# Moving the slot clearings into the second stage and the first half's expert choice ahead of later statistics and normalisation

### Which function is being tuned?

```python
def ffn(h):                                    # 4,096 tokens, 14 experts, hidden size 256
    x = h.reshape(-1, 128)
    logits = x @ router_w
    assignments = jnp.argmax(logits, axis=-1)
    weights = softmax(logits)[token, assignments]
    hid = gelu(x @ w1[assignments] + b1[assignments])
    return (hid @ w2[assignments] + b2[assignments]) * weights

x = x + 0.5 * ffn(layernorm(x))
x = x + attention(layernorm(x))                # 16 heads of 8, rotary positions
x = x + 0.5 * ffn(layernorm(x))
```

### What was edited?

The two DMAs that clear the slots are issued by SyncE at the head of the second stage, ahead of the expert weights, no longer at the end of setup. VectorE waits in setup for its own clearing of the source tile. In the second stage VectorE normalises batches 0 and 1 directly one after the other, takes the statistics of batch 2, and then chooses and places the first half; the statistics of batch 3 and the normalisation of batches 2 and 3 follow behind. The last batch's root moves on GpSimd behind the first four scatters.

```diff
@@ setup_stage
                 sp.dma_start(m.x[:, b, :, :], x[b, :, :].rearrange("(i p) d -> p i d", p=P)).then_inc(m.x_loaded[b], 16)
-            sp.wait_ge(zeros_set, 1)
-
-            for h in range(2):
-                sp.dma_start(m.slots_in[h].rearrange("n p d -> p n d"), m.zeros[:, :].unsqueeze(1).to_broadcast([P, HB, D]))\
-                    .then_inc(m.slots_cleared, 16)
@@
             dve.memset(m.ones[:, :], 1.0).then_inc(ones_set, 1)
+            dve.wait_ge(zeros_set, 1)
             dve.wait_ge(ones_set, 1)
@@ ffn_stage, SyncE
         def _(sp):
+            if attention:
+
+                for h in range(2):
+                    sp.dma_start(m.slots_in[h].rearrange("n p d -> p n d"), m.zeros[:, :].unsqueeze(1).to_broadcast([P, HB, D]))\
+                        .then_inc(m.slots_cleared, 16)
             sp.dma_start(m.wx[:, :, W1:W1 + F], w1.rearrange("e p f -> p e f")).then_inc(w_loaded, 16)
@@ ffn_stage, GpSimd
             if attention:
-                for b in range(B):
+                for b in range(B - 1):
                     layer_norm_roots(pool, m, rt, b)
 
             pool.wait_ge(m.slots_cleared, 32)
             for c in range(rt.CHUNKS):
                 rt.scatter(pool, c)
-                if c == 0 and not attention:
+                if c == 0:
                     layer_norm_roots(pool, m, rt, B - 1)
@@ ffn_stage, VectorE
                 stats(0)
                 stats(1)
-                for b in range(2):
-                    rt.normalise(dve, b)
-                    stats(b + 2)
-                rt.normalise(dve, 2)
-                rt.normalise(dve, 3)
+                rt.normalise(dve, 0)
+                rt.normalise(dve, 1)
+                stats(2)
                 rt.choose(dve, 0, rt.CHUNKS // 2)
                 rt.divide(dve, 0)
                 rt.place(dve, 0)
+                stats(3)
+                rt.normalise(dve, 2)
+                rt.normalise(dve, 3)
             else:
```

### Where does the old version spend its time?

How to read it: one execution, slowest core, us unless ns; L and a number is a source line. 1 busy time by engine, 2 the same in 40 slices (tenths; PEclk the granted TensorE clock), 3 DMA queues, 4 the chain that set the end, 5 groups by cost and what they waited for, 6 DMA issues and landing times. The chain is left out here.

```text
span 1103.8 us, 16514 instructions
## 1 busy us (share of the span) xinstructions
PE 967.4 (88%) x5702; PEld 444.9 (40%) x5702; DVE 883.7 (80%) x1836; ACT 681.7 (62%) x1507; POOL 209.6 (19%) x274
## 2 busy tenths in 40 slices
PE   2559857799999999999999999999999998965980
PEld 2559834212333333333333333333333334444980
DVE  5737768899989989899999998998999984555672
ACT  1147636504777777777777777777777775733860
POOL 2471567600000000000000000000000000137155
PEclk9999968757999999999999999999999999986995
DMA  9934414931102012010110220201202000054544
GB/s 301 217 123 122 133 34 148 266 133 45 34 12 45 2 45 45 1 45 24 23 45 2 44 44 2 46 8 38 45 1 46 2 1 3 1 150 127 153 138 115
DMA packets 96780, 77.63 MB, mean 70 GB/s; under 512 B 14505, under 2 KB 79045, under 8 KB 96709
## 3 DMA queue, kind: packets, MB, share of 16 engines
q1 hardware_dynamic: 92613, 68.32, 23.3%
q0 software_dynamic: 4096, 8.40, 2.5%
HBM read 43.96 MB, written 31.06 MB: 68 GB/s over the span
## 5 line engine op out<-in xcount | busy, mean ns | idle before, releaser
L1105 DVE TENSOR_REDUCE half_maxima<-turn 128x1 f32<-128x512 f32 x1024 | 626.4, 681 | 64.2 <-PE turn L1064 64.2
L1230 ACT ACTIVATE shared<-scores 128x512 f32<-128x512 f32 x1004 | 512.0, 602 | 215.6 <-PE scores L1155 214.6
L1064 PE MATMUL turn<-k_stacks,q_stacks 96*128 96x512 bf16 x1024 | 388.7, 400 | 8.7 <-DMA k_stacks<-k_parts 6.4
L1155 PE MATMUL scores<-q_stacks,k_stacks 99*128 99x512 bf16 x1004 | 359.7, 380 | 2.0 <-ACT shared L1230 1.0
L1064 PEld LDWEIGHTS turn<-k_stacks,q_stacks 96*128 96x128 bf16 x1024 | 100.0, 98 | 251.6 <-DVE half_maxima L1105 154.5
L1155 PEld LDWEIGHTS scores<-q_stacks,k_stacks 99*128 99x128 bf16 x1004 | 97.6, 97 | 130.0 <-ACT shared L1230 73.4
L1169 PE MATMUL av<-shared,v_group 128*32 128x512 f32 x1024 | 123.1, 598 | 0.0
L1169 PE MATMUL av<-shared,rope_tables 128*32 128x512 f32 x1024 | 123.1, 598 | 0.0
L1332 POOL TENSOR_TENSOR maxima_negated<-zeros,maxima 128x32 f32<-128x32 f32 x16 | 4.0, 253 | 476.2 <-DVE maxima L1089 476.2
L384 POOL DMA_INDIRECT attn_tokens<-slots_out,slot_indices x64 | 63.9, 998 | 76.9 <-DMA slots_out<-scratch 53.8
L267 POOL DMA_INDIRECT slots_in<-attn_tokens,slot_indices x64 | 64.2, 1003 | 64.9 <-DVE slot_indices L338 46.1
(11 more groups left out here) (154 smaller groups left out, 765.4 us busy)
## 6 DMA issues: line engine op xcount, KB each, us to landing
q_stacks<-q_parts SPq DMA_DIRECT2D x16, 576.0 KB
k_stacks<-k_parts SPq DMA_DIRECT2D x48, 192.0 KB
scratch<-slots_in SPq DMA_DIRECT2D x20, 384.0 KB, 3.8
slots_out<-scratch SPq DMA_DIRECT2D x20, 384.0 KB, 2.6
q_parts<-shared SPq DMA_DIRECT2D x18, 256.0 KB, 4.2
q_parts<-attn_tokens SPq DMA_DIRECT2D x18, 256.0 KB, 5.4
slots_in<-zeros SPq DMA_DIRECT2D x2, 1920.0 KB, 13.0
shared<-in_L_ffn_w_dram SPq DMA_DIRECT2D x2, 1792.0 KB, 11.0
```

The source lines that it names most:

```text
L1064: last = pe.matmul(out, m.qs[0:SHIFT, uu, h, qt * P:(qt + 1) * P], m.ks[0:SHIFT, uu, h, c * HALF:(c + 1) * HALF], start=True, stop=True)
L1105: dve.tensor_reduce(m.half_maxima[:, uu % 2, j % NC, j // NC:j // NC + 1], src, AX.X, ALU.max)\
L1155: pe.matmul(bank[:, :], m.ks[0:KROWS, u, h, s * P:(s + 1) * P], m.qs[0:KROWS, u, h, c * HALF:(c + 1) * HALF], start=True, stop=True).then_ ...
L1230: act.activation(m.probs[:, s % 2, h, c * HALF:(c + 1) * HALF], bank[:, :], ACT.Exp, scale=SCALE).then_inc(exp_done, 1)
```

### What were the times without the change?

| what | value |
|---|---|
| time, median of 3 runs | 1105.14 us (1104.29 to 1105.77) |
| the profiled execution, its own time | 1105.51 us |
| its span in the profile | 1103.8 us |
| TensorE matmul busy | 967.4 us (88%) |
| VectorE busy | 883.7 us (80%) |
| ScalarE busy | 681.7 us (62%) |
| GpSimd busy | 209.6 us (19%) |
| mean granted TensorE clock | 0.937 of full speed |

### Did it help?

Faster: a run takes 0.51% less time than it did.

| | before | after |
|---|---|---|
| time, median | 1105.14 us | 1098.59 us |
| range of the runs | 1104.29 to 1106.19 us | 1098.07 to 1100.96 us |
| the profiled execution, its span | 1103.8 us | 1096.3 us |
| first block of the first feed-forward starts | 67.30 us | 60.80 us |

The ratio of the times is 0.9949, with a 95% interval of 0.9938 to 0.9959: faster by about half a per cent, 6.55 us between the medians (by the ratio 5.6 us). The forecast was 1097.4 us, in a range of 1095.0 to 1100.2 us.

What follows compares the result with a forecast made beforehand. Up to 67 us a chain, not an engine, was taken to bound the kernel. Its terms, 7.8 + 1.8 - 1.75, took about 7.8 us off the first block's start, kept to the end: 1097.4 us, range 1095.0 to 1100.2.

Steps and rivals of the forecast that it cites:

- Main cause: End of setup: the second stage no longer waits for SyncE to issue two slot clearings, 7.8 us gone from the chain.
- The reordering: Second stage, up to the first choice: back-to-back normalising saves about 1.8 us; the last root between the scatters costs 1.75 us.
- the sum: Start of the first block: 7.8 + 1.8 - 1.75, about 7.8 us sooner.
- the root's cost: First half's scatters, which the first blocks await: the last root now stands between them, 1.75 us lost.
- Kept to the end: Behind the first block's start: all is unchanged, so the gain of about 7.8 us lasts to the kernel's end.
- The second half: Its choice comes some 11 us later against the first scatter, its scatters finish some 3 us later, about 5 us in hand.
- The way to slower that was named: Clearings land only with the weights near 41 us, scatters start no earlier, 2.6 us added, 1107.7 us; chance of slower 0.03.

### Why the prediction held, and which step of it missed

- **Main cause, right.** The prediction held that setup ended only when SyncE had issued two slot clearings, 7.80 us, and that without them the next stage would start 7.8 us sooner. It started 7.79 us sooner, at 5.95 instead of 13.74 us, the token loads having been issued ahead. With the clearings moved and nothing reordered the first block started 5.16 us sooner and the kernel took 0.9956 of the time before (0.9937 to 0.9975); with the reordering alone 0.20 us sooner, and 0.9997 (0.9985 to 1.0008). So the moved clearings are most of the gain, which for the whole change is 6.55 us in the median: in the traces they alone bring 5.16 of the 6.50 us at the first block.
- **The reordering, right at the first block, in both terms and in their sum.** Forecast were 1.8 us gained by normalising two batches back to back and 1.75 us lost by the last root between the scatters. In the changed kernel the first scatter came 1.79 us sooner against the stage's start and the sixteen scatters took 1.43 us longer; alone, the reordering gained 1.55 us and lost 1.43 us. Behind the first block it is not settled: with the reordering alone the trace was 1.81 us ahead when the eighth round was stored, but the time showed no difference clear of noise.
- **A term missing from the sum: landing.** The prediction let the first load follow the last scatter at the distance of before. It was 1.29 us and became 3.08 us. The cause is traffic that before was over when the last scatters landed: fills of a few constant rows of the attention's operands, issued until 47.27 us in the changed kernel and still moving until 55.7 us. Of the 256 increments by which the sixteen scatters report their landing, the last ten came behind the fills' last packet, from 56.19 to 57.01 us. With these fills issued 54 to 61 us later the distance was 1.29 us again and the first block started 1.76 us sooner. The terms of the sum came to 7.79 + 1.79 - 1.43 = 8.15 us, and the load itself was 0.14 us shorter; less the 1.79 us of landing, the shift of the first block was 6.50 us instead of 7.8 us.
- **With the missing term, the root's cost is no longer what holds the block.** With the root taken from between the scatters the last of them ended 1.64 us sooner, and the load behind it was issued at 57.36 us, against 57.02 us: the last increments came behind the fills either way, whose last packet ended at 56.5 us there and at 55.7 us in the changed kernel. The 1.43 us and the 1.79 us aren't two independent costs; the end of the fills' traffic sets the load.
- **"Kept to the end" held by luck.** The shift was 6.50 us at the first block, 7.42 us at the first round's store, 7.89 us at the eighth's, 7.5 us in the spans of the two profiled executions, and 6.55 us between the medians. The eighth round's 7.89 us match the forecast 7.8 us because 1.30 us missing at the first block and 1.39 us gained behind it nearly cancel, and neither was foreseen. Part of the 0.92 us gained in the first round goes with TensorE: it stood idle 11.46 us before its first block instead of 19.06 us, and the transposes of a block fell from 0.42 to 0.27 us 4.5 us after the first block's start (at 65.27 us) instead of 6.4 us (at 73.69 us). In the other kernels, too, the first round was shorter where TensorE had stood idle for less: from first block to store it took 9.88 us behind 9.60 and 9.73 us of idle time, 10.26 us behind 14.82 us and 10.42 us behind 20.90 us, though the kernel before, with 10.92 us behind 19.06 us, doesn't fit the order. That the shorter idle time is the cause wasn't tried by itself.
- **The second half, half right.** Its choice was to come some 11 us later against the first scatter: it came 14.85 us after it instead of 4.18 us. Its scatters were to finish some 3 us later against the first block; the last began 13.8 us after it, against 14.1 us before. Their slots held GpSimd up little (it waited 0.73 us for them where it usually stands 0.30 us between two scatters), and the first block itself came 1.30 us later than forecast. They had time in hand, as forecast: the last was issued by 75.62 us, and the load that waits for them at 84.69 us.
- **The way to slower that was named** (clearings landing only with the weights, near 41 us) did not occur: the clearings had a median of 12.8 us from issue to landing, and the first scatter waited for the slot numbers, at 31.61 us.

The Trainium skill, "DMA: Bandwidth & Descriptors", section "Queues, rings and completion order", says that each DMA engine takes turns among the queues it has work for, and that a semaphore's increment lands only after every earlier write of that engine, across its queues. By that rule a scatter issued by GpSimd is reported late where a fill of SyncE's queue still holds one of its engines; the trace agrees, with 4.0 us to land beside the fills and 2.2 us without them, and with the last ten increments behind the fills' last packet. No run separates the taking of turns from the order of the increments. The section "Why a DMA increments its semaphore by 16 and not by 1" says that a transfer is spread over the largest number of engines, up to 16, that divides its slowest dimension on both sides; an estimate from that page for the fill of three rows is three engines, a busy share of 3/16 or 0.19. In the trace the fills' queue was busy 0.10 of the 16 engines' time from 51 to 55.5 us, below that share, which fits few busy engines, but no run here shows which engines they were.

### What carries over to other kernels?

Here the end of setup waited for 7.80 us of issuing DMAs that nobody needed yet: issuing that stands behind the last needed load belongs at the head of the next stage, if no reader comes too soon. When a chain is pulled forward, look at what else is in the DMA queues at the new time of each of its transfers; a transfer that met no other traffic before may now run beside some, as the last scatters did here beside the fills. And an instruction's cost on an engine is not its cost on the chain: take it out first, as with the root here (the last scatter ended 1.64 us sooner, the first block started no sooner), before a rearrangement is made for it.

### What did the hardware show unexpectedly?

A small DMA can occupy its queue for long. The last of the fills writes 96 KB to three partitions; its packets went on for 8.5 us after SyncE had issued it (47.27 to 55.7 us), from 51 us on at a tenth of the DMA engines' capacity.

What issuing costs SyncE is not fixed by the DMA. In the changed kernel it needed 6.54 us for a fill of 768 KB and 4.72 us for the one of 96 KB, issued right behind the weights and the other loads. Issued one by one between the rounds, the same two took 0.98 and 0.76 us. SyncE's timeline of that kernel:

```profile
95.89 0.98 SPq L124 DMA_DIRECT2D k_stacks<-zeros  x1
...
103.12 0.76 SPq L124 DMA_DIRECT2D k_stacks<-ones_bf  x1
```

Whether the 7.80 us of the two clearings, 1.80 and 5.96 us for DMAs of equal size, are of the same kind wasn't tried.

A copy on VectorE that meets GpSimd clearing a tile is slow. Timelines of the kernel before, VectorE and GpSimd:

```profile
79.11 0.49 DVE L687 COPY shared<-shared 128x642 f32 x1
...
81.84 2.30 DVE L687 COPY shared<-shared 128x642 f32 x1
...
82.54 1.24 POOL L131 MEMSET v_group<- 128x1344 f32 x1
```

The copy that overlaps the memset takes 2.30 us, most of its neighbours 0.48 to 0.50 us. The changed kernel shows the same pair (a copy of 2.30 us at 74.91 us, the memset at 75.61 us), so it has no part in the difference. In all six kernels one copy overlaps this memset, wherever it falls between 73.10 and 83.73 us; it takes 1.53 to 2.30 us and ends 0.35 to 0.36 us after the memset. The Trainium skill, "GPSIMD Engine Reference", section "Specifications", says that GpSimd shares its SBUF interfaces with VectorE, with contention for some of VectorE's modes; the pairs agree, though no run here took the memset out.
